# Low-bit selection matrices of a graph kernel laid out in pairs of items and compared with two operands

## The chip, the cores and the metric

The kernel runs on 1 core of one Trainium2 chip. The metric is the device time of one execution in microseconds (us). VectorE is DVE in the profile, ScalarE is ACT, GpSimd is POOL, SyncE is SP, and TensorE is PE (matmul) and PEld (weight load).

## The reference

Four graph layers work on 3125 nodes of 128 features and 100000 edges (`src`, `dst`, sorted by `dst`), each followed by a residual and a normalisation. The first takes a segment maximum, the second a weighted segment sum, the third (three rounds) a sum weighted by a softmax over each node's edges, the fourth the same with four heads. What this case touches is the maximum of the first layer and the sums of the second and third:

```python
# layer 1
diff = h[src] - h[dst]
seg_max = jax.ops.segment_max(diff, dst, num_segments=n)
# layers 2 and 3 (msgs: rows of src times one number for each edge)
lap = jax.ops.segment_sum(msgs, dst, num_segments=n)
z_neighbor = jax.ops.segment_sum(z_src * alpha[:, None], dst, num_segments=N)
```

## The kernel before

**Tiles.** The edges are 784 tiles of 128 (`TILES`), handled as 49 iterations (`ITERS`) of 16 tiles (`U`), each in 4 groups of 4 tiles (`NG`, `G`).

**The maximum pass** (`_max_pass`, L1059) runs once. GpSimd gathers, for each tile, 128 rows of the node table with one indirect DMA (`_gathers`, L711; the issue is L724) into a ring of 16 tiles. It may refill a group's place when PE has turned the group that was there (`rows_turned`). PE turns four tiles into PSUM (L1200), VectorE runs the scan of maxima over them (L1143), PE turns the result back (L1208), ScalarE copies it (L1183) and SP stores it (L1096). ScalarE also stages the next indices (`_stage`, L748). Beside the scans of each group 0, VectorE does pieces of other work for iterations 0 to 30 (`_work_build` and `_work_read`, L969 and L1011; L979, L982, L1028 to L1031 and others), among it the tables `key16` and `lo_s`, 2400 entries wide (L1018, L1020).

**Items and their matrices.** The edges are also seen as 2400 items (`ITEMS`) of up to 128 edges, one edge on each partition. An item needs two matrices of ones and zeros: `lo_hot`, 128 x 128, which marks the low 7 bits of each edge's source, and `hi_hot`, 128 x 50 (`HIREL`), which marks its high bits and its place. `_hot_build` (L1047) makes them for 20 items (`HOT`) at a time, behind the scans of groups 1 to 3 from iteration 9 on: 120 groups. `lo_hot` is made by 20 one-operand comparisons of 128 elements (L1054), each with a row of numbers `iota_l` against one column of `lo_s`, and lies item after item. `hi_hot` is made by one two-operand comparison of 1000 elements (L1055) and lies in pairs of items: the same column of items n and n + 1 stands side by side, so that the innermost two elements of both inputs are adjacent. SP stores both to memory (`keep_pairs`, L1099; `l_d` by L1102, `m_d` by L1104), and `pairs_kept` guards the buffers.

**The pair passes** (`_pair_pass`, L1282) run four times: once in the second layer, three times in the third. Each reads all 2400 items in 60 chunks of 40 (`CI`) into two buffers (L1301, L1305). VectorE multiplies `hi_hot` by three bf16 parts of the edge weights into `me` (L1341, three instructions of 2000 elements a chunk), also in pairs. PE then does for each item and part one matmul (L1399), with the item's `lo_hot` as weights and 50 columns of `me`, read with a step of 4 bytes. ScalarE copies ten items at a time to `mix` (L1367), and PE multiplies the node rows by `mix` in f32 (L1415). GpSimd writes the sums to the nodes (L1448).

Every stage ends with its block; the next begins when its engines are done. The third layer's logits and softmax lie between the pair passes, and the fourth layer has gathers of its own (L724 again) and no pair pass.

Of the kernel before, what the change touches and what calls it, by code (L numbers as in the profile page):

```python
# [82 lines left out]
CB = CI // HOT  # L83
WORK_I = NPIECE + NT + 1
# [33 lines left out]
class Kernel:  # L118
# [430 lines left out]
    def edge_work(self):  # L549

        self.code16 = self.sb("code16", [CT, PARTS, CH, P], BF16)
        self.lo16_c = self.sb("lo16_c", [CT, CH, P], BF16)
        self.tile16 = self.sb("tile16", [CT, 2, CH, P], BF16)
        self.dst16 = self.sb("dst16", [CT, 2, CH, P + 1], BF16)
        self.first_i, self.next_i, self.first_n, self.next_n = (
            self.sb(n, [CT, CH]) for n in ("first_i", "next_i", "first_n", "next_n"))
        self.node_p = self.sb("node_p", [P, NT])
        self.key16, self.lo_s = self.sb("key16", [P, ITEMS], BF16), self.sb("lo_s", [P, ITEMS])
        by_b = lambda v: v.rearrange("(p j) -> p j", p=P)
        by_c = lambda v: v.rearrange("(c t e) -> t c e", c=CH, t=CT)  # L560
        with self.scope():
            self._edge_structure(by_b, by_c)
# [388 lines left out]
    def max_pass(self, table):  # L951

        with self.scope():
# [5 lines left out]
            self.lo_hot, self.hi_hot = self.sb("lo_hot", [P, HOT_G, HOT, P], BF16), self.sb("hi_hot", [P, HOT_G, HOT // 2, HIREL, 2], BF16)  # L959
            self.iota_l, self.iota_c = self.sb("iota_l", [P, P], BF16), self.sb("iota_c", [P, HIREL, 2], BF16)  # L960
# [86 lines left out]
    def _hot_build(self, dve, i, g):  # L1047
# [4 lines left out]
        for n in range(HOT):  # L1052
            here = bass.ds((i * HOT_G + g - 1) * HOT + n, 1)
            v.tensor_scalar(self.lo_hot[:, g - 1, n], self.iota_l[:], self.lo_s[:, here], None, ALU.is_equal)  # L1054
# [4 lines left out]
    def _max_pass(self, table, item_i):  # L1059
# [4 lines left out]
        with nc.Block() as block:  # L1064
# [6 lines left out]
            def _(dve):  # L1071
                v.memset(scan[:], -BIG)
                v.memset(self.go[:, 0:1], 0.0)
                v.tensor_copy(self.iota_l[:], self.iota_w[:, 0:P])
# [9 lines left out]
        with nc.Block() as block:  # L1084
# [4 lines left out]
            def _(sp):  # L1089
# [9 lines left out]
                def keep_pairs(i, g):  # L1099
# [3 lines left out]
                                 self.lo_hot[:, g - 1].rearrange("p n l -> p (n l)")).then_inc(self.pairs_kept[g].sem, 16)  # L1103
# [163 lines left out]
    def pair_pass(self, shares_d, rows, spare=None):  # L1267

        with self.scope():  # L1270
            self.e3 = self.sb("e3", [P, PARTS, ITEMS], BF16)
            sb = self.sb
            self.lo_hot, self.hi_hot = sb("lo_hot", [P, 2, CI, P], BF16), sb("hi_hot", [P, 2, CI // 2, HIREL, 2], BF16)
# [8 lines left out]
    def _pair_pass(self, shares, rows):  # L1282
# [11 lines left out]
        with nc.Block() as block:  # L1294
            @block.sync
            def _(sp):
                for ch in range(NCH):
# [7 lines left out]
                    sp.dma_start(lo_hot[:, s].rearrange("p n c -> p (n c)"),  # L1305
# [70 lines left out]
            def _(pe):  # L1376
# [9 lines left out]
                def build(g, a, before=None, done=None):  # L1386

                    for c in range(CPG):
# [4 lines left out]
                        for b in range(BPC):  # L1393
                            pe.wait_ge(self.bank_read.sem, read0 + 1 + g * BPG + c * BPC + b)
                            for n in range(BI):
                                at = b * BANK + n * HIREL
                                item = b * BI + n
                                for part in range(PARTS):
                                    last = nc.tensor.matmul(ps[:, at:at + HIREL], lo_hot[:, s, item, :], me[:, s, part, item // 2, :, item % 2],  # L1399
# [850 lines left out]
```

## Time and profile before

| | |
|---|---|
| median of 3 runs | 5416.52 us (5406.11 to 5424.2) |
| the profiled execution | 5414.84 us |
| its span | 5413.1 us |
| busy PE, PEld | 3396.1 us (63%), 2837.2 us (52%) |
| busy DVE | 3604.1 us (67%) |
| busy ACT, POOL | 1226.9 us (23%), 2066.2 us (38%) |
| granted PE clock, mean | 0.768 of full speed |
| DMA, mean over the span | 192 GB/s |

Shares of the span say little here, as the stages have different bounds; each stage has to be read by itself. A stretch row gives for each engine its busy time and, in brackets, the number of instructions. A row of a group gives what the engine did, how often, its busy time in all, the mean of one, and the idle time of the engine just before such instructions with what ended it. "Issue" is idle time for which the profile shows nothing that was waited for.

### The profile page before, as it was taken

Reading aid. Unit: us, or ns where it says so; the run is one execution under the profiler, and the core shown is the slowest. Engines: PE = TensorE matmul, PEld = TensorE weight load, DVE = VectorE, ACT = ScalarE, POOL = GpSimd, SP = SyncE. Lnnn points to the kernel's source line nnn. Section 1 sums busy time; section 2 is a strip of 40 time slices with the busy share of each in tenths; the row PEclk is TensorE's granted clock in tenths of the full one; section 3 lists DMA queues with packets and bytes.
Section 4 is the critical chain, followed back from the end, with each engine's and each line's share of the span. In section 5 each row is a group of like instructions: output and inputs, shape, how many; then the busy total and the mean of one; then the engine's idle time right before and its main releaser. Section 6 shows DMA issues by size and latency. Waiting matters only on the chain. (4 is left out here: it accounts for less than half of the span.)

```text
span 5413.1 us, 121565 instructions
## 1 busy us (share of the span) xinstructions
PE 3396.1 (63%) x45122; PEld 2837.2 (52%) x45123; DVE 3604.1 (67%) x7791; ACT 1226.9 (23%) x1757; POOL 2066.2 (38%) x2007
## 2 busy tenths in 40 slices
PE   1554444325599556699775997749992666109991
PEld 0343333323599532699524997319981555108881
DVE  3579998763655459655397553876542999548885
ACT  0111111102366200466202663006650000000000
POOL 0677777760211020111101111211112777777772
PEclk9765555558799878799897998879995555559995
DMA  3468888860577248677395774857762777444441
GB/s 65 107 169 253 257 260 273 264 200 3 204 281 283 84 137 214 220 277 287 111 263 176 282 280 146 228 165 284 280 220 59 224 221 221 149 123 129 122 119 48
DMA packets 466847, 1040.10 MB, mean 192 GB/s; under 512 B 77241, under 2 KB 252559, under 8 KB 435544
## 3 DMA queue, kind: packets, MB, share of 16 engines
q1 hardware_dynamic: 384632, 882.78, 50.0%
q0 software_dynamic: 63968, 119.13, 8.7%
q10 hardware_dynamic: 17856, 32.51, 1.6%
q8 instruction: 303, 4.96, 0.4%
q14 instruction: 88, 0.72, 0.0%
HBM read 815.09 MB, written 223.99 MB: 192 GB/s over the span
## 5 line engine op out<-in xcount | busy, mean ns | idle before, releaser
L724 POOL DMA_INDIRECT rows<-table,idx_now x1568 | 1577.1, 1006 | 521.6 <-issue 455.9
L1341 DVE TENSOR_TENSOR me<-hi_hot,e 128x2000 bf16<-128x2000 bf16 x720 | 820.7, 1196 | 631.9 <-DMA hi_hot<-m_d 503.9
L1367 ACT COPY mix<-ps 128x500 f32<-128x500 f32 x960 | 952.4, 1152 | 771.0 <-PE ps L1399 768.6
L1399 PEld LDWEIGHTS ps<-me,lo_hot 128*128 128x128 bf16 x28800 | 779.8, 96 | 83.4 <-DVE me L1341 44.7
L1399 PE MATMUL ps<-me,lo_hot 128*128 128x50 bf16 x28800 | 786.7, 186 | 53.4 <-DVE me L1341 40.8
L1415 PE MATMUL ps<-mix,y 128*128 128x240 f32 x3000 | 645.9, 369 | 2.0 <-ACT mix L1367 1.1
L1415 PEld LDWEIGHTS ps<-mix,y 128*128 128x128 f32 x3000 | 556.1, 190 | 36.4 <-ACT mix L1367 1.7
L1448 POOL DMA_INDIRECT agg<-by_item,to_node x120 | 157.4, 1312 | 1036.9 <-ACT by_item L1358 1000.9
L1054 DVE TENSOR_SCALAR lo_hot<-iota_l,lo_s 128x128 bf16<-128x128 bf16 x2400 | 410.6, 285 | 0.0
L1200 PE MATMUL ps<-ident,rows 128*128 128x128 f32 x784 | 201.7, 408 | 326.1 <-DMA rows<-table,idx_now 325.8
L1740 DVE SCALAR_TENSOR_TENSOR prod<-hi_b,hi_p,ps 96x784 bf16<-96x784 bf16 x384 | 391.6, 1020 | 8.1 <-DMA hi_b<-hi_d 5.6
L1561 PE MATMUL ps<-u,lo_hot 128*128 128x100 bf16 x2352 | 252.7, 273 | 213.2 <-DVE hi_mask L1584 212.5
L1208 PE MATMUL ps<-ident,scan 128*128 128x128 f32 x784 | 202.3, 410 | 251.9 <-DVE scan L1143 251.8
L1143 DVE TENSOR_TENSOR_SCAN scan<-mask,scan,ps 128x512 f32<-128x512 bf16 x196 | 249.6, 1273 | 158.6 <-PE ps L1200 156.7
L1200 PEld LDWEIGHTS ps<-ident,rows 128*128 128x128 f32 x784 | 141.2, 211 | 369.7 <-DMA rows<-table,idx_now 225.8
L748 ACT COPY idx_now<-idx_a 128x4 int32 (+1 forms) x392 | 75.8, 195 | 1069.0 <-DMA rows<-table,idx_now 982.3
L1183 ACT COPY back<-ps 128x512 f32<-128x512 f32 x196 | 114.9, 586 | 887.6 <-PE ps L1208 887.6
L1755 PE MATMUL ps<-prod,row_sel 96*128 96x392 bf16 x768 | 225.8, 381 | 126.6 <-DVE prod L1740 124.9
L1208 PEld LDWEIGHTS ps<-ident,scan 128*128 128x128 f32 x784 | 149.1, 215 | 284.4 <-DVE scan L1143 262.7
L1442 POOL DMA_INDIRECT share_rows<-al_d,tile_i x60 | 65.8, 1097 | 593.0 <-POOLq L180 549.2
L1561 PEld LDWEIGHTS ps<-u,lo_hot 128*128 128x128 bf16 x2352 | 171.7, 120 | 222.6 <-issue 222.6
L910 DVE TENSOR_SCALAR ind<-iota_w,rel_a 128x256 f32<-128x256 f32 x784 | 245.8, 375 | 58.2 <-PE ps L812 50.6
(383 smaller groups left out, 4695.0 us busy)
## 6 DMA issues: line engine op xcount, KB each, us to landing
lo_hot<-l_d SPq DMA_DIRECT2D x240, 1280.0 KB
hi_hot<-m_d SPq DMA_DIRECT2D x240, 500.0 KB, 6.4
l_d<-lo_hot SPq DMA_DIRECT2D x120, 640.0 KB, 4.0
lo_b<-lo_d SPq DMA_DIRECT2D x192, 392.0 KB, 6.4
hi_b<-hi_d SPq DMA_DIRECT2D x192, 294.0 KB, 5.3
scan_d<-back SPq DMA_DIRECT2D x196, 256.0 KB, 3.6
ahead<-rows ACTq DMA_DIRECT2D x124, 256.0 KB
early<-ahead SPq DMA_DIRECT2D x124, 256.0 KB, 2.7
```

The costliest lines, as they stand in the source:

```text
L724: nc.gpsimd.indirect_dma_start(out=self.rows[:, t, :], out_offset=None, in_=table, in_offset=bass.IndirectOffsetOnAxis(ap=self.idx_now[:, ...
L910: last = nc.vector.tensor_scalar(ind, self.iota_w[:], self.rel_a[:, col], None, ALU.is_equal)
L1054: v.tensor_scalar(self.lo_hot[:, g - 1, n], self.iota_l[:], self.lo_s[:, here], None, ALU.is_equal)
L1143: v.tensor_tensor_scan(out=scan[:, g % 2, :], data0=self.mask[:, g, :], data1=ps[:, (g % 2) * BANK:(g % 2 + 1) * BANK], initial=scan[:, (g ...
L1200: last = nc.tensor.transpose(ps[:, at:at + P], self.rows[:, g * G + k, :], self.ident[:])
L1208: last = nc.tensor.transpose(ps[:, at:at + P], scan[:, g % 2, k * P:(k + 1) * P], self.ident[:])
L1341: last = v.tensor_tensor(me[:, s, n], hi_hot[:, s], self.e3[:, n, ch * CI:(ch + 1) * CI].rearrange("p (n t) -> p n t", t=2).unsqueeze(2).t ...
L1367: nc.scalar.copy(mix[:, g % 2, :, :, b * BI:(b + 1) * BI].rearrange("p h r i -> p i h r"), ps[:, at:at + BI * HIREL].rearrange("p (i h r) ...
L1399: last = nc.tensor.matmul(ps[:, at:at + HIREL], lo_hot[:, s, item, :], me[:, s, part, item // 2, :, item % 2], start=part == 0, stop=part ...
L1415: last = nc.tensor.matmul(ps[:, y_at(a):y_at(a) + REL * GI], rows[:, h, :], mix[:, a, h].rearrange("p r i -> p (r i)"), start=h == 0, stop ...
L1561: nc.tensor.matmul(ps[:, at:at + ku * NT], self.lo_hot[:, h, c], u3[:, n].rearrange("p k i -> p (k i)"), start=n == 0, stop=n == 2)
L1740: v.scalar_tensor_tensor(out=prod[:, p % 2], in0=hi_b[:, s, p % 2, :].rearrange("p (h c) -> p h c", h=2), scalar=self.hi_p[0:PH, 0:1], in1 ...
```

## The change

`lo_hot` takes the layout in pairs too: column l of items n and n + 1 stand side by side. Twenty one-operand comparisons of 128 elements become two two-operand comparisons (`SPLIT` is 5 pairs, 5 x 128 x 2 = 1280 elements each). `iota_l` therefore holds each number twice, and `lo_s` becomes bf16, since it is now an operand and no longer a scalar for each partition. The stores and loads move the same bytes. PE reads the weights of an item with a step of two bf16 elements, 4 bytes.

```diff
--- before.py
+++ after.py
@@ -81,6 +81,7 @@
 HOT_G = NG - 1
 HOT = 20
 CB = CI // HOT
+SPLIT = 5
 WORK_I = NPIECE + NT + 1
 assert (ITERS - HOT_I0) * HOT_G * HOT == ITEMS
 LATE_INDEX = 8 * FARIDX
@@ -555,7 +556,7 @@
         self.first_i, self.next_i, self.first_n, self.next_n = (
             self.sb(n, [CT, CH]) for n in ("first_i", "next_i", "first_n", "next_n"))
         self.node_p = self.sb("node_p", [P, NT])
-        self.key16, self.lo_s = self.sb("key16", [P, ITEMS], BF16), self.sb("lo_s", [P, ITEMS])
+        self.key16, self.lo_s = self.sb("key16", [P, ITEMS], BF16), self.sb("lo_s", [P, ITEMS], BF16)
         by_b = lambda v: v.rearrange("(p j) -> p j", p=P)
         by_c = lambda v: v.rearrange("(c t e) -> t c e", c=CH, t=CT)
         with self.scope():
@@ -956,8 +957,8 @@
             self.back = self.sb("back", [P, NG, G, D])
             self.mask = self.sb("mask", [P, NG, G * P], BF16)
             self.hot = self.sb("hot", [CT, CH, PIECE + 1], BF16)
-            self.lo_hot, self.hi_hot = self.sb("lo_hot", [P, HOT_G, HOT, P], BF16), self.sb("hi_hot", [P, HOT_G, HOT // 2, HIREL, 2], BF16)
-            self.iota_l, self.iota_c = self.sb("iota_l", [P, P], BF16), self.sb("iota_c", [P, HIREL, 2], BF16)
+            self.lo_hot, self.hi_hot = self.sb("lo_hot", [P, HOT_G, HOT // 2, P, 2], BF16), self.sb("hi_hot", [P, HOT_G, HOT // 2, HIREL, 2], BF16)
+            self.iota_l, self.iota_c = self.sb("iota_l", [P, P, 2], BF16), self.sb("iota_c", [P, HIREL, 2], BF16)
             self.tile_w = self.sb("tile_w", [P, ITEMS + 1])
             self.at_most, self.equal = (self.sb(n, [P, P]) for n in ("at_most", "equal"))
             self.item_p, self.last_f = self.sb("item_p", [P, NGI]), self.sb("last_f", [P, NT])
@@ -1049,9 +1050,10 @@
 
         v = self.nc.vector
         at = bass.ds((i * HOT_G + g - 1) * HOT, HOT)
-        for n in range(HOT):
-            here = bass.ds((i * HOT_G + g - 1) * HOT + n, 1)
-            v.tensor_scalar(self.lo_hot[:, g - 1, n], self.iota_l[:], self.lo_s[:, here], None, ALU.is_equal)
+        for n in range(0, HOT // 2, SPLIT):
+            here = bass.ds((i * HOT_G + g - 1) * HOT + 2 * n, 2 * SPLIT)
+            v.tensor_tensor(self.lo_hot[:, g - 1, n:n + SPLIT], self.iota_l[:].unsqueeze(1).to_broadcast([P, SPLIT, P, 2]),
+                            self.lo_s[:, here].rearrange("p (n t) -> p n t", t=2).unsqueeze(2).to_broadcast([P, SPLIT, P, 2]), ALU.is_equal)
         v.tensor_tensor(self.hi_hot[:, g - 1], self.iota_c[:].unsqueeze(1).to_broadcast([P, HOT // 2, HIREL, 2]),
                         self.key16[:, at].rearrange("p (n t) -> p n t", t=2).unsqueeze(2).to_broadcast([P, HOT // 2, HIREL, 2]),
                         ALU.is_equal).then_inc(self.pairs_made.sem, 1)
@@ -1071,7 +1073,7 @@
             def _(dve):
                 v.memset(scan[:], -BIG)
                 v.memset(self.go[:, 0:1], 0.0)
-                v.tensor_copy(self.iota_l[:], self.iota_w[:, 0:P])
+                v.tensor_copy(self.iota_l[:], self.iota_w[:, 0:P].unsqueeze(2).to_broadcast([P, P, 2]))
                 v.tensor_copy(self.iota_c[:], self.iota_w[:, 0:HIREL].unsqueeze(2).to_broadcast([P, HIREL, 2]))
                 dve.wait_ge(self.pool_done.sem, made + 1)
                 self.link(dve, v.tensor_copy(self.item_p[:], item_i[:]))
@@ -1100,7 +1102,7 @@
                     n = i * HOT_G + g - 1
                     sp.wait_ge(self.pairs_made.sem, pairs0 + 1 + n)
                     sp.dma_start(self.l_d[:, bass.ds(n * (HOT * P), HOT * P)],
-                                 self.lo_hot[:, g - 1].rearrange("p n l -> p (n l)")).then_inc(self.pairs_kept[g].sem, 16)
+                                 self.lo_hot[:, g - 1].rearrange("p n l t -> p (n l t)")).then_inc(self.pairs_kept[g].sem, 16)
                     sp.dma_start(self.m_d[:, bass.ds(n * (HOT * HIREL), HOT * HIREL)],
                                  self.hi_hot[:, g - 1].rearrange("p n l t -> p (n l t)")).then_inc(self.pairs_kept[g].sem, 16)
 
@@ -1270,7 +1272,7 @@
         with self.scope():
             self.e3 = self.sb("e3", [P, PARTS, ITEMS], BF16)
             sb = self.sb
-            self.lo_hot, self.hi_hot = sb("lo_hot", [P, 2, CI, P], BF16), sb("hi_hot", [P, 2, CI // 2, HIREL, 2], BF16)
+            self.lo_hot, self.hi_hot = sb("lo_hot", [P, 2, CI // 2, P, 2], BF16), sb("hi_hot", [P, 2, CI // 2, HIREL, 2], BF16)
             self.me = sb("me", [P, 2, PARTS, CI // 2, HIREL, 2], BF16)
             self.mix = sb("mix", [P, 2, NT, REL, GI])
             self.merged = sb("merged", [P, 2, REL, GI])
@@ -1302,7 +1304,7 @@
                                  self.m_d[:, ch * CI * HIREL:(ch + 1) * CI * HIREL]).then_inc(self.m_in[s].sem, 16)
                     if ch >= 2:
                         sp.wait_ge(self.bank_built.sem, built0 + BPC * (ch - 1))
-                    sp.dma_start(lo_hot[:, s].rearrange("p n c -> p (n c)"),
+                    sp.dma_start(lo_hot[:, s].rearrange("p n c t -> p (n c t)"),
                                  self.l_d[:, ch * CI * P:(ch + 1) * CI * P]).then_inc(self.l_in[s].sem, 16)
 
             @block.vector
@@ -1396,7 +1398,7 @@
                                 at = b * BANK + n * HIREL
                                 item = b * BI + n
                                 for part in range(PARTS):
-                                    last = nc.tensor.matmul(ps[:, at:at + HIREL], lo_hot[:, s, item, :], me[:, s, part, item // 2, :, item % 2],
+                                    last = nc.tensor.matmul(ps[:, at:at + HIREL], lo_hot[:, s, item // 2, :, item % 2], me[:, s, part, item // 2, :, item % 2],
                                                             start=part == 0, stop=part == PARTS - 1)
                             last.then_inc(self.bank_built.sem, 1)
                         if ch < NPIECE - 1:
```

## Rows read from the trace of the kernel before

**Rows 1.** Stretches, maximum pass: us, PE, PEld, DVE, ACT, POOL, clock, DMA, GB/s
```profile
365.00:820.00 455.00, 204.32 (x1002) 163.53 (x1002) 451.90 (x1866) 59.12 (x174) 344.82 (x355) 0.52 0.84 256
820.00:1180.00 360.00, 138.96 (x568) 110.77 (x568) 299.00 (x1207) 48.47 (x139) 266.05 (x273) 0.52 0.85 265
```

**Rows 2.** Groups by line, 365-1180 us: count | busy, mean ns | idle
```profile
L724 POOL DMA_INDIRECT rows<-table,idx_now x627 | 611.0, 974 | 193.4 <-issue 189.4 <-PE ps L1200 2.7 <-ACT idx_now L748 1.2
L1054 DVE TENSOR_SCALAR lo_hot<-iota_l,lo_s 128x128 bf16<-128x128 bf16 x2400 | 410.6, 285 | 0.0
L1143 DVE TENSOR_TENSOR_SCAN scan<-mask,scan,ps 128x512 f32<-128x512 bf16 x158 | 201.0, 1272 | 60.3 <-PE ps L1200 59.2 <-DVE last_n L1162 0.5
...
L1055 DVE TENSOR_TENSOR hi_hot<-iota_c,key 128x1000 bf16<-128x1000 bf16 x120 | 80.1, 668 | 0.0
```

**Rows 3.** Timeline, POOL and DVE, maximum pass: start us, us, engine, line
```profile
368.66 1.04 POOL L724 DMA_INDIRECT rows<-table,idx_now  x1 [0.30 <-issue]
...
1001.53 0.95 POOL L724 DMA_INDIRECT rows<-table,idx_now  x1 [0.30 <-issue]
1002.78 1.51 POOL L724 DMA_INDIRECT rows<-table,idx_now  x1 [0.30 <-issue]
...
1002.81 0.67 DVE L1055 TENSOR_TENSOR hi_hot<-iota_c,key 128x1000 bf16<-128x1000 bf16 x1
...
1008.36 1.52 POOL L724 DMA_INDIRECT rows<-table,idx_now  x1 [0.30 <-issue]
...
1008.39 0.67 DVE L1055 TENSOR_TENSOR hi_hot<-iota_c,key 128x1000 bf16<-128x1000 bf16 x1
...
1013.49 0.67 DVE L1055 TENSOR_TENSOR hi_hot<-iota_c,key 128x1000 bf16<-128x1000 bf16 x1
...
1013.94 1.03 POOL L724 DMA_INDIRECT rows<-table,idx_now  x1 [0.30 <-issue]
...
1159.10 1.04 POOL L724 DMA_INDIRECT rows<-table,idx_now  x1 [0.30 <-issue]
...
1165.28 3.32 DVE L1054 TENSOR_SCALAR lo_hot<-iota_l,lo_s 128x128 bf16<-128x128 bf16 x20
...
1166.68 0.99 POOL L724 DMA_INDIRECT rows<-table,idx_now  x1 [0.30 <-issue]
```

**Rows 4.** A stretch of the first pair pass, columns as in rows 1
```profile
1600.00:1800.00 200.00, 197.41 (x4126) 188.08 (x4123) 106.53 (x107) 120.91 (x131) 28.11 (x20) 1.00 0.74 270
```

**Rows 5.** Timeline of PE, first pair pass: one chunk cold, one warm
```profile
1406.65 4.64 PEld L1399 LDWEIGHTS ps<-me,lo_hot 128*128 128x128 bf16 x120 [6.97 <-DVE me L1341]
...
1717.58 3.29 PEld L1399 LDWEIGHTS ps<-me,lo_hot 128*128 128x128 bf16 x120
...
1720.96 3.54 PEld L1415 LDWEIGHTS ps<-mix,x 128*128 128x128 f32 x18
```

**Rows 6.** Groups of the page, pair passes, columns as in rows 2
```profile
L1341 DVE TENSOR_TENSOR me<-hi_hot,e 128x2000 bf16<-128x2000 bf16 x720 | 820.7, 1196 | 631.9 <-DMA hi_hot<-m_d 503.9 <-PE ps L1399 125.3 <-DVE e L798 2.2
...
L1399 PEld LDWEIGHTS ps<-me,lo_hot 128*128 128x128 bf16 x28800 | 779.8, 96 | 83.4 <-DVE me L1341 44.7 <-issue 12.7
```

**Rows 7.** Timeline of DVE and POOL, first pair pass
```profile
1701.60 3.42 DVE L1341 TENSOR_TENSOR me<-hi_hot,e 128x2000 bf16<-128x2000 bf16 x3 [2.71 <-DMA hi_hot<-m_d]
...
1702.87 1.92 POOL L1448 DMA_INDIRECT agg<-z,to_node  x1 [16.59 <-ACT z L1358]
```

**Rows 8.** Timeline, end of the maximum pass
```profile
1167.98 0.98 POOL L724 DMA_INDIRECT rows<-table,idx_now  x1 [0.30 <-issue]
...
1172.22 1.11 PE L1200 MATMUL ps<-ident,rows 128*128 128x128 f32 x4 [3.57 <-DMA rows<-table,idx_now]
...
1174.11 1.27 DVE L1143 TENSOR_TENSOR_SCAN scan<-mask,scan,ps 128x512 f32<-128x512 bf16 x1
...
1175.30 3.31 DVE L1054 TENSOR_SCALAR lo_hot<-iota_l,lo_s 128x128 bf16<-128x128 bf16 x20
```

**Rows 9.** DMA issues: KB each, median us to landing
```profile
l_d<-lo_hot SPq DMA_DIRECT2D x120, 640.0 KB, 4.0
```

## The prediction

> **What bounds the kernel now.** The table of the stages comes first, because the change touches two of them only: the pass that makes the matrices of low bits and of high bits, once, beside the running maxima (the "maximum pass"; low bits at line 1054), and the four passes that read them back (the "pair passes", line 1399). In the first, from 365 to 1180 us, two engines look full [rows 1]: VectorE is busy 451.90 of 455 us in the first part and 299.00 of 360 in the second. GpSimd shows 344.82 and 266.05, so it seems the freer one. The grouped rows of the same stretch correct that [rows 2]. Its 627 gathers took 611.0 us, and of the 193.4 us of idle time before them 189.4 went to "issue"; only 3.9 us went to a wait for another engine. 611.0 + 193.4 = 804.4 us of 815: GpSimd issues one gather after the other all the time, 0.94 us plus a gap of 0.30 us, a step of 1.25 us undisturbed [rows 3]. 627 x 1.25 = 784 us; what is above it, 20.6 us, is lost in some way. The queue of gathers, not VectorE, sets the length of this stage. VectorE's 17.4 us of room in [rows 2], 60.3 us of idle time before the scans, says the same.
>
> In the pair passes PE is the bound: 197.41 of 200 us are busy [rows 4]. A chunk of 40 items is 120 pairs of weight load and matmul in 3.29 us, 27.4 ns a pair, and then 17 or so f32 matmuls in 3.5 us [rows 5]. There is no slack there: a nanosecond on each of the 28800 weight loads [rows 6] is 28.8 us of kernel time.
>
> **Part 1, fewer instructions on VectorE.** Today 20 comparisons a group, 2400 in all, cover 410.6 us [rows 2], 3.42 us a group. The new instruction has the form of line 1055 (16-bit operands, two inputs with broadcast, pairs innermost), 668 ns for 1000 elements [rows 2]; line 1341, the same form, takes 1196 ns for 2000 [rows 6]. That is 0.528 ns an element, so 5 x 128 x 2 = 1280 elements take 668 + 280 x 0.528 = 816 ns. Three of line 1341 in a row take 3.42 us [rows 7], so each starts about 0.08 us before the last one ends: 0.74 us a step, 1.48 us a group. VectorE saves 410.6 - 120 x 1.48 = 233 us of work. The register operations of the loop go too. Almost nothing of this reaches the end, as GpSimd's queue covers it. What does: (a) GpSimd's waits for others, 3.9 us in [rows 2], most of them the gap of 0.3 us that it has anyway; I found one real wait of 1.4 us and some parts of a microsecond, and take -1.5 us. (b) The tail. After the last gather (1167.98) come scan, low bits and high bits, and their stores [rows 8]. The last low-bit run is 3.31 us and becomes 1.56: -1.8 us. Its scan starts at 1174.11, 0.8 us after the transpose that ends at 1173.33, since VectorE is still busy: -0.8 us. Sum of (a) and (b): -4 us.
>
> **Part 2, what the new instructions do to GpSimd.** Look at the gathers beside line 1055 [rows 3]. The gather of 1002.78 takes 1.51 us where its neighbours take 0.95; the two-operand comparison runs from 1002.81 to 1003.48. At 1008.36 it is 1.52 beside one that ends at 1009.06. At 1013.94 it is 1.03 beside one that ends at 1014.16. Each time the gather ends 0.82 us after the comparison did. So a gather wants something about 0.12 us after its start, and if a two-operand comparison is running it waits until that instruction ends. [Rows 7] show it with three long ones back to back: the gather of 1702.87 meets the second (about 1702.74 to 1703.94), takes 1.92 us, and ends 0.85 us after it; it is let in between two instructions, and the third does not hold it. Beside the run of line 1054 a gather takes 0.95 (1001.53) to 0.99 us (1166.68) [rows 3]. This is what will be paid for: each group of low bits goes from 20 short holds to 2 of 0.82 us.
>
> The working, in the time of one group: holds from 0 to 0.82, 0.74 to 1.56, and 1.48 to 2.15 (line 1055, as now). A request falls anywhere in the first 1.25 us. Below 0.82 (66%) it waits 0.41 us on average, and the next comes 1.24 us after the release, at 2.06, and waits 0.09. Above (34%) it waits until 1.56, 0.53 us on average, and the next is free. 0.66 x 0.50 + 0.34 x 0.53 = 0.51 us, times 120 groups = 61 us. By the same method line 1055 alone costs today 0.67 x 0.67 / 2 / 1.25 = 0.18 us a group, 21.5 us. Going through the stage gather by gather (first 368.66, last 1159.10, [rows 3]), 54 of the 120 held one up, for 12 us together, 0.57 of that; VectorE is nearly full and so runs in step with GpSimd, and often misses it. Gathers in the run of line 1054 lose 7 us together, and the chain of line 982 (a comparison beside the picking of nodes), which stays, 2 us: 12 + 7 + 2 is the 20.6 us above. The 7 us go. So part 2 is between 61 x 0.57 - 19 = +16 us and 61 - 19 = +42 us. I take +32, nearer to the upper end, as VectorE no longer runs full and the point where a scan starts then moves with the arrival of gathers rather than with GpSimd's step.
>
> The row says that only the instruction under way holds a gather, for its length, and that the short one-operand ones cost 7 us in all. The Trainium skill (SBUF — State Buffer, on the port pair shared by VectorE and GpSimd) says that the pair is an exclusive lock, held for a full instruction by a VectorE instruction in a two-port mode or with two SBUF inputs, and that descriptor writing on GpSimd stops meanwhile; by it this change trades many short locks for few long ones. The trace agrees on the two-operand ones (1.51 us in place of 0.95).
>
> **Part 3, PE reads its weights with a step of 4 bytes.** No weights of the trace are read so. From below: nothing, since the other operand of the same matmul, `me`, is read with that very step now, 50 columns in each 27.4 ns [rows 5], and the columns alone are 50 / 2.4 = 20.8 ns at the granted clock of 1.00 [rows 4]; a gain is left out, because the same 128 columns are loaded. From above: the load takes twice its share, 27.4 ns more on each of 28800, +789 us. A narrower clue: while the clock was still low after a pause, 120 pairs took 4.64 us [rows 5], 38.7 ns a pair, so the pair stretches with the clock as its matmul does and the load has some room under it. I take 0, by the row of the same bytes read by the same engine. 
>
> **Part 4, the rest together, 0.** `lo_s` in bf16: its five copies of line 1020 read PSUM as before, and values up to 127 are exact. `iota_l` with twice the elements is one copy, once. The stores of `l_d` move 640 KB each as before [rows 9], and the loads as much as before; SP passes the same waits and issues. The order of VectorE is the same, its wait for `pairs_kept` comes up to 1.9 us sooner after the scan, where the stores of the same buffer are 20 us old and land in 4.0 us [rows 9]: no wait.
>
> **Sum.** -4 + 32 + 0 + 0 = +28 us on the profiled execution of 5414.8 us (its span is 5413.1), which is 2 us below the median of the three times, 5416.5. I forecast 5443 us, 0.5% slower. About 0.3% (16 us) is what a measurement of this kernel can tell from no change.
>
> **Rivals.**
> 1. *The holds rarely meet a gather, and the freed work counts* (the other side). Place: the same stage. If scan starts happen to fall so that the three holds sit between requests, all 20.6 us that gathers lose now come back except line 982's 2 us, and the 4 us of part 1: 5415 - 19 - 4 = 5392 us. It decides if part 2 comes out below -12 us, that is if a group of gathers loses less than 0.06 us to the three holds (120 x 0.06 = 7, and 7 - 19 = -12). For it: VectorE's phase follows GpSimd's, and today's cost is only 0.57 of the average. Against it: the holds cover 2.15 us in a row and requests come each 1.25 us, so at least one request of every group always falls in them. Chance 0.07. More than 23 us cannot be won, since the gathers' own 784 us remain.
> 2. *Both effects cancel.* The short holds of line 1054 cost more than I could see, or requests fall late in each hold: part 2 costs 0 to +18 us, and the kernel takes about 5423 us. For it is the lower end of part 2, +16, with the 4 us of part 1 against it. Chance 0.23. If each of the 20 one-operand comparisons held the gathers for the 0.17 us that it adds to its run, they would cost 20 x 0.17 x 0.17 / 2 / 1.25 = 0.23 us a group, 28 us that now go: 61 - 21.5 - 28 - 4 = +8 us, 5423 us. The trace has 7 us for them, not 28. The Trainium skill's rule of the lock (SBUF — State Buffer) makes one-operand instructions in a two-port mode hold for their whole length, and so speaks for this rival.
> 3. *PE's stepped weights cost time.* Any 1 ns a pair is 28.8 us, and the full doubling gives 5443 + 789 = 6232 us. For it: no room on PE [rows 4]. Against: the moving operand. Chance 0.06.
> 4. *The change does nothing to VectorE*, as the new instruction runs at half my rate (1280 elements in 1.35 us): then holds are longer and the cost is about twice, +75 us, 5490 us. Against it is line 1055, the same form. Chance 0.03.
>
> The forecast itself has 0.61. Faster by more than 0.3%: 0.08; within: 0.22; slower: 0.70. The range has to hold part 2's two ends, half of rival 2, and some room above for holds that meet two gathers more often: 5408 to 5484 us. Rivals 1, 3 and 4 lie mostly outside it.
>
> **What would show it.** In the changed profile: line 1054 has 240 instructions of about 816 ns, VectorE's busy time is some 230 us lower, and its idle time before line 1143 is longer by about as much. Line 724 in the same stretch has a mean above 974 ns, near 1.03 us, with gathers of 1.2 to 1.7 us beside line 1054, and still "issue" before nearly all. The stage ends about 28 us later; everything after it keeps its length, and line 1399 still takes 3.2 to 3.3 us for 120. It is wrong if line 724's mean falls, if a group of gathers waits for PE or ACT, or if line 1399's run of 120 has grown.

## The result, and the profile after

The changed kernel takes 5475.0 us (median of 4 runs, 5466.8 to 5479.8), against 5412.8 us for the kernel before on the same chip: ratio 1.0111, 95% interval 1.0088 to 1.0134. The profiled execution took 5477.4 us, its span is 5475.6 us, 62.5 us more than before. The forecast was +28 us (5443), with a range of 5408 to 5484: the direction came, at 2.2 times the size.

The stretches of the maximum pass, columns as in [rows 1]; the stage is longer, so the second stretch ends at 1240:

```profile
365.00:820.00 455.00, 188.79 (x936) 158.88 (x936) 319.44 (x653) 54.95 (x162) 356.25 (x325) 0.55 0.78 237
820.00:1240.00 420.00, 153.19 (x634) 122.59 (x634) 219.37 (x262) 52.65 (x153) 312.60 (x304) 0.53 0.81 250
```

The groups by line of the same pass, columns as in [rows 2] (L725 is the gather, L1145 the scan, L1055 the low-bit and L1057 the high-bit comparison):

```profile
L725 POOL DMA_INDIRECT rows<-table,idx_now x628 | 669.8, 1067 | 191.4 <-issue 174.6 <-PE ps L1202 10.1 <-ACT idx_now L749 6.7
L1145 DVE TENSOR_TENSOR_SCAN scan<-mask,scan,ps 128x512 f32<-128x512 bf16 x159 | 203.3, 1278 | 326.3 <-PE ps L1202 326.1
L1055 DVE TENSOR_TENSOR lo_hot<-iota_l,lo_s 128x1280 bf16<-128x1280 bf16 x240 | 184.5, 810 | 0.0
L1057 DVE TENSOR_TENSOR hi_hot<-iota_c,key 128x1000 bf16<-128x1000 bf16 x120 | 80.8, 673 | 0.0
```

Against [rows 2], the low-bit comparisons fall from 410.6 to 184.5 us and the idle time before the scans rises from 60.3 to 326.3: VectorE got all that it was to get, and has no use for it. GpSimd's gathers and the gaps before them rise from 804.4 to 861.2 us, +56.8, all of it in the mean of a gather (974 to 1067 ns); the gaps are 2 us less. The last gather starts at 1223.99 in place of 1167.98 [rows 8], and the stage that follows begins 56.2 us later (1239.99 in place of 1183.75). The rest is in the pair passes, whose four lengths (first weight load of L1401 to the start of the last matmul of the node product) sum to 1645.5 us against 1635.1.

Timeline of VectorE and GpSimd, in the loop part (iterations 31 to 48), columns as in [rows 3]:

```profile
1003.72 1.28 DVE L1145 TENSOR_TENSOR_SCAN scan<-mask,scan,ps 128x512 f32<-128x512 bf16 x1 [1.56 <-PE ps L1202]
...
1004.91 1.53 DVE L1055 TENSOR_TENSOR lo_hot<-iota_l,lo_s 128x1280 bf16<-128x1280 bf16 x2
1004.99 1.54 POOL L725 DMA_INDIRECT rows<-table,idx_now  x1 [0.30 <-issue]
1006.37 0.67 DVE L1057 TENSOR_TENSOR hi_hot<-iota_c,key 128x1000 bf16<-128x1000 bf16 x1
1006.83 1.02 POOL L725 DMA_INDIRECT rows<-table,idx_now  x1 [0.30 <-issue]
```

This is the forecast's picture: the first comparison runs from 1004.91 to about 1005.7, the gather of 1004.99 ends 0.8 us later, at 1006.53. In the part whose iterations are written out (9 to 30) there is another one:

```profile
365.84 1.53 DVE L1055 TENSOR_TENSOR lo_hot<-iota_l,lo_s 128x1280 bf16<-128x1280 bf16 x2
366.58 2.20 POOL L725 DMA_INDIRECT rows<-table,idx_now  x1 [0.30 <-issue]
367.30 0.67 DVE L1057 TENSOR_TENSOR hi_hot<-iota_c,key 128x1000 bf16<-128x1000 bf16 x1
...
369.08 1.53 DVE L1055 TENSOR_TENSOR lo_hot<-iota_l,lo_s 128x1280 bf16<-128x1280 bf16 x2
369.09 2.92 POOL L725 DMA_INDIRECT rows<-table,idx_now  x1 [0.30 <-issue]
370.53 0.67 DVE L1057 TENSOR_TENSOR hi_hot<-iota_c,key 128x1000 bf16<-128x1000 bf16 x1
```

The gather of 369.09 would be let in at 369.9 if only the instruction under way held it, and would last 1.6 us. It ends at 372.01, 0.81 us after the high-bit comparison ends (371.20): it was held through all three.

To put a number on this I took each gather, its time above 0.945 us, and the VectorE instruction that runs 0.12 us after the gather's start. Before, 18.5 us went in this way: 54 gathers met a high-bit comparison and lost 12.1, those beside low-bit comparisons lost 3.9, lines 979 and 982 cost 2.5. (The 20.6 us of the prediction are the time above a step of 1.25 us, another measure.) After, 123 gathers meet a low-bit comparison and lose 70.2 us, 68 meet a high-bit one and lose 5.1, line 983 costs about 1: 76.3 us in all. That is 57.8 more; less the 2 us of gaps it is the whole +56. Of the 70.2 us, the loop part (from 846 us on) has 21.5 (0.39 us for each of 55), the written-out part 48.7 (0.72 for each of 68). In the written-out part 23 gathers last 1.94 to 2.93 us, and all 23 are let in only after the high-bit comparison. What they spent past the end of the comparison that they met is 22.4 us.

One thing goes with it. All 23 came in groups whose scan VectorE had begun without idle time before it, with work waiting behind it. Of the 78 gathers that met a low-bit comparison where VectorE had been idle before the scan, none was held past the next end. Without idle time 23 others were let in at the next end, so this is a condition and not yet a rule.

The page's rows for the weight load and matmul of the pairs, columns as in [rows 6]:

```profile
L1401 PEld LDWEIGHTS ps<-me,lo_hot 128*128 128x128 bf16 x28800 | 790.0, 98 | 81.8 <-DVE me L1343 44.9
L1401 PE MATMUL ps<-me,lo_hot 128*128 128x50 bf16 x28800 | 796.6, 187 | 50.8 <-DVE me L1343 41.6
```

96.5 ns became 97.6 (printed as 96 and 98), and a chunk of 120 pairs takes 3.34 to 3.35 us where it took 3.29 to 3.30 [rows 5], 0.4 ns a pair:

```profile
1774.27 3.34 PEld L1401 LDWEIGHTS ps<-me,lo_hot 128*128 128x128 bf16 x120
```

### The profile page after: what moved, and what is told of

Read it like the earlier page. It is cut to its first block and busy times, and to the rows that moved or that the text cites. A ratio compares the mean times of both kernels' runs of the same rounds, so it can differ in the third digit from the quotient of the medians.

```text
span 5475.6 us, 118433 instructions
## 1 busy us (share of the span) xinstructions
PE 3383.6 (62%) x45122; PEld 2847.4 (52%) x45123; DVE 3386.3 (62%) x5631; ACT 1246.3 (23%) x1757; POOL 2121.4 (39%) x2007
## 5 line engine op out<-in xcount | busy, mean ns | idle before, releaser
L725 POOL DMA_INDIRECT rows<-table,idx_now x1568 | 1635.2, 1043 | 519.8 <-issue 438.4
L1369 ACT COPY mix<-ps 128x500 f32<-128x500 f32 x960 | 971.9, 1181 | 764.0 <-PE ps L1401 762.1
L1401 PEld LDWEIGHTS ps<-me,lo_hot 128*128 128x128 bf16 x28800 | 790.0, 98 | 81.8 <-DVE me L1343 44.9
L1401 PE MATMUL ps<-me,lo_hot 128*128 128x50 bf16 x28800 | 796.6, 187 | 50.8 <-DVE me L1343 41.6
L1145 DVE TENSOR_TENSOR_SCAN scan<-mask,scan,ps 128x512 f32<-128x512 bf16 x196 | 250.6, 1278 | 424.4 <-PE ps L1202 423.4
L1757 PE MATMUL ps<-prod,row_sel 96*128 96x392 bf16 x768 | 213.4, 363 | 143.6 <-DVE prod L1742 142.9
L813 PE MATMUL ps<-early,ind 128*128 128x128 f32 x1984 | 248.2, 280 | 15.4 <-DVE early L919 14.5
L813 PEld LDWEIGHTS ps<-early,ind 128*128 128x128 f32 x1984 | 230.4, 191 | 29.9 <-issue 28.6
L1767 PE MATMUL ps<-lo_hot,u 128*96 128x392 bf16 x768 | 219.4, 371 | 24.2 <-DVE lo_hot L1730 21.4
```

Source lines behind the costliest of these rows:

```text
L725: nc.gpsimd.indirect_dma_start(out=self.rows[:, t, :], out_offset=None, in_=table, in_offset=bass.IndirectOffsetOnAxis(ap=self.idx_now[:, ...
L813: last = nc.tensor.matmul(ps[:, bass.ds(w * P + half * P, D)], ind, rows[k], start=False, stop=True, skip_group_check=True)
L1145: v.tensor_tensor_scan(out=scan[:, g % 2, :], data0=self.mask[:, g, :], data1=ps[:, (g % 2) * BANK:(g % 2 + 1) * BANK], initial=scan[:, (g ...
L1369: nc.scalar.copy(mix[:, g % 2, :, :, b * BI:(b + 1) * BI].rearrange("p h r i -> p i h r"), ps[:, at:at + BI * HIREL].rearrange("p (i h r) ...
L1767: last = nc.tensor.matmul(ps[0:PH, at:at + HALF], stationary, lo_hot[:, p % 2, h * HALF:(h + 1) * HALF], start=True, stop=True)
```

## The experiments

All ran in five rounds beside the kernel before. In two of them (e1, e2) PE takes other columns as weights, so the sums of the pair passes are those of other numbers.

**e1, the stepped read alone.** The kernel before, and PE reads every second element of its unpaired matrix:

```diff
-lo_hot[:, s, item, :]
+lo_hot[:, s, item // 2 * 2:item // 2 * 2 + 2, :].rearrange("p n (c t) -> p (n c) t", t=2)[:, :, item % 2]
```

> The kernel before, with one edit: PE reads the low-bit weights of an item with a step of 4 bytes out of the unpaired matrix, so the sums of the pair passes are wrong numbers; every instruction, transfer and wait is as before. Theory H (holds): the maximum pass is as before, 815 us from 365 us on, its gathers 0.974 us on average. Theory S (the stepped read has a small price, the +6 us seen in the four pair passes of the changed kernel): 120 pairs of load and matmul take about 3.33 us for 3.29, +6 to +8 us in all, about 5420. Rival N (the step is free, the pair passes differ by the DMA's timing): within 2 us of the kernel before. Rival F (the step is what costs, all of it): +60 us.

Measured: 1.0025 (1.0014 to 1.0035). The maximum pass is that of before (gathers 611.0 us, gaps 193.1, last gather 1167.81). Weight loads of the pairs:

```profile
L1399 PEld LDWEIGHTS ps<-me,lo_hot 128*128 128x128 bf16 x28800 | 788.9, 98 | 82.8 <-DVE me L1341 46.0
```

The pair passes sum to 1642.2 us, 7 more than before, and a warm chunk takes 3.34 to 3.35 us as in the changed kernel. Over 28800 pairs 0.4 ns would be 11.5 us. The sums of the pair passes alone are a blunter witness: over all profiles of this case the nine with the stepped read have 1640.7 to 1646.6 us, the four without 1632.6 to 1639.5, and the means are 8 apart. The step costs some 8 to 11 us: small, but not nothing. (The span of this execution is 12.5 us longer; 7 of it lie between the pair passes, where nothing was changed, so differences of that size there mean nothing.)

**e2, all but the stepped read.** The changed kernel, and PE reads 128 adjacent elements:

```diff
-lo_hot[:, s, item // 2, :, item % 2]
+lo_hot[:, s].rearrange("p n c t -> p (n c t)")[:, item * P:(item + 1) * P]
```

> The changed kernel with its two-operand comparisons and its pair layout, but PE reads 128 adjacent elements as weights (out of the paired matrix, so wrong numbers in the sums). H: the maximum pass keeps its +56 us. S: the pair passes give their 6 to 8 us back, about 5467 to 5469. N: 5473 to 5475. F: back to 5413.

Measured: 1.011 (1.0091 to 1.0129). The weight loads are back at 96 ns (779.6 us) and the pair passes at 1632.5; the last gather starts at 1215.78, with 61.3 us lost beside low-bit comparisons. So the two effects are apart in the profile, by stage; the whole times cannot tell them apart, as this ratio is that of the changed kernel (1.0111). Between its last gather and that of the changed kernel are 8 us, and 18 gathers were held to the end of the run where there it was 23: so much can differ between two profiles with the same maximum pass.

**e3, one long comparison.** `SPLIT = 10`: one of 2560 elements, 1467 ns.

> The changed kernel with one comparison of 2560 elements in place of two of 1280 (1.49 us). H: the same VectorE work minus 0.08 us a group, but a gather that meets it waits up to 1.4 us: a group loses about 0.75 us in place of 0.61, and more where VectorE has a backlog; the kernel takes 5490 to 5515 us. Rival V (what costs is the amount of two-operand elements, or their memory traffic, not the length of one instruction): 5475, no change.

Measured: 1.0169 (1.0149 to 1.019). 126 gathers met it and lost 98.5 us, 0.782 us each; the last gather starts at 1245.95. A longer instruction holds longer, as forecast. Here too 22 gathers, all in the written-out part and behind a scan without idle time before it, were held through the high-bit comparison as well, and lost 33.7 of the 98.5 us.

**e4, ten short comparisons.** `SPLIT = 1`: 256 elements, 281 ns. If only the instruction under way holds a gather, this must be cheap.

> The changed kernel with ten comparisons of 256 elements (about 0.275 us each, 2.0 us a group). H: a gather waits at most 0.27 us where only the instruction under way holds it: a group loses about 0.3 us in place of 0.61, and the kernel takes 5430 to 5445 us. If a hold is kept over the whole run wherever VectorE has a backlog of ready instructions (theory B), the groups 1 of iterations 9 to 30 still lose over 1 us each, and 5445 to 5460 us result. Rival V: 5475, or more for the added instructions.

Measured: 1.0229 (1.0211 to 1.0247), the slowest of all. 178 gathers lost 130.7 us, 0.734 each, and the last starts at 1287.82. Its timeline, VectorE and GpSimd:

```profile
626.10 2.08 DVE L1055 TENSOR_TENSOR lo_hot<-iota_l,lo_s 128x256 bf16<-128x256 bf16 x10
626.35 1.03 POOL L725 DMA_INDIRECT rows<-table,idx_now  x1 [0.30 <-issue]
627.68 1.90 POOL L725 DMA_INDIRECT rows<-table,idx_now  x1 [0.30 <-issue]
628.10 0.67 DVE L1057 TENSOR_TENSOR hi_hot<-iota_c,key 128x1000 bf16<-128x1000 bf16 x1
...
629.88 2.08 DVE L1055 TENSOR_TENSOR lo_hot<-iota_l,lo_s 128x256 bf16<-128x256 bf16 x10
629.89 3.47 POOL L725 DMA_INDIRECT rows<-table,idx_now  x1 [0.31 <-issue]
631.88 0.67 DVE L1057 TENSOR_TENSOR hi_hot<-iota_c,key 128x1000 bf16<-128x1000 bf16 x1
```

The gather of 629.89 ends at 633.36, 0.81 us after the high-bit comparison: it was held over eleven instructions with ten ends between them. That of 626.35 was let in at the next end, with eight low-bit comparisons still to come. So my rule, and this expectation, fall. Of the gathers of this run that met a low-bit comparison, 83 were held to the end of the whole run and lost 126.6 us, 51 were let in at the next end and lost 4.2, the rest lost nothing, and none was let in at an end between. What decides was the open question.

**e5, the low-bit comparison reads PSUM.** The layout of before, one comparison of 2560 elements whose first operand is the row of numbers in f32 in PSUM bank 5, 2798 ns. The rival was that any long VectorE instruction holds.

```diff
+v.tensor_tensor(self.lo_hot[:, g - 1], self.ps[:, 5 * BANK:5 * BANK + P].unsqueeze(1).to_broadcast([P, HOT, P]),
+                self.lo_s[:, at].unsqueeze(2).to_broadcast([P, HOT, P]), ALU.is_equal)
```

> The kernel before with its unpaired layout, but the 20 comparisons of a group are one two-operand comparison of 2560 elements whose first operand, the row of numbers, lies in PSUM in f32 (bank 5, free by then); lo_s is bf16. By the row of an f32 PSUM operand (800 elements in 0.98 us) it takes about 2.8 us. Theory H, in the form that an instruction with two SBUF inputs holds the gathers: this one holds none, though it is twice as long as the longest so far; only the high-bit comparison does, and the gathers lose 10 to 20 us as in the kernel before: 5400 to 5416 us. Rival L (any long VectorE instruction holds them): a group loses over 1.2 us, 5550 us or more.

Measured: 0.9989 (0.9979 to 0.9999). No gather is held beside it; the high-bit comparisons, still from SBUF, held 55 for 14.5 us. Neither length nor the two operands as such hold GpSimd. The run changed the element type and the rate too (1.1 ns an element in place of 0.57), so that a fast form of the comparison might be what holds; line 982 of the kernel before speaks against it. It has two SBUF inputs and takes 347 ns for 128 elements, and 27 of the 30 gathers that meet it are lengthened, by 2.2 us in all. The Trainium skill (SBUF — State Buffer, on the shared port pair) names just this condition, an instruction with two SBUF inputs against a GpSimd operation that reads SBUF (the gather reads `idx_now`), and the run agrees: 0 us lost at 2798 ns.

**e6, both comparisons read PSUM.** As e5, and `iota_c` comes from the same bank.

> The same, and the high-bit comparison of 1000 elements takes its numbers from PSUM too (about 1.2 us for 0.67). H: nothing in the hot groups holds a gather, of the 20.6 us lost some 2 to 5 stay (line 982's chain, and a wait where VectorE lags); VectorE's work per iteration is about that of before. 5392 to 5402 us, faster than both kernels. If VectorE's longer instructions make it the bound of iterations 9 to 30, it shows as waits of the gathers for PE, and 5400 to 5420 us. Rival L: 5600 us.

Measured: 0.9966 (0.9953 to 0.9978), 5404.2 us, faster than both kernels. Its groups by line in the maximum pass, then a stretch of its timeline:

```profile
L724 POOL DMA_INDIRECT rows<-table,idx_now x628 | 594.7, 947 | 198.9 <-issue 194.6 <-PE ps L1201 2.1 <-ACT idx_now L748 2.1
L1052 DVE TENSOR_TENSOR lo_hot<-ps,lo_s 128x2560 bf16<-128x2560 f32 x120 | 335.7, 2798 | 0.0
```

```profile
999.59 2.80 DVE L1052 TENSOR_TENSOR lo_hot<-ps,lo_s 128x2560 bf16<-128x2560 f32 x1
1000.27 0.94 POOL L724 DMA_INDIRECT rows<-table,idx_now  x1 [0.30 <-issue]
1001.53 0.94 POOL L724 DMA_INDIRECT rows<-table,idx_now  x1 [0.31 <-issue]
1002.30 1.19 DVE L1054 TENSOR_TENSOR hi_hot<-ps,key 128x1000 bf16<-128x1000 f32 x1
1002.78 0.94 POOL L724 DMA_INDIRECT rows<-table,idx_now  x1 [0.30 <-ACT idx_now L748]
```

No gather that meets one of the comparisons takes over 0.96 us. The gain is 11.5 us at the last gather (1156.48), not the 18.5 lost before, since VectorE now falls behind in iterations 9 to 30 and GpSimd waits 7.5 us for it.

**e7, a wait between.** The changed kernel, and in iterations 9 to 30 VectorE waits for its own semaphore after each low-bit comparison, so that the next one does not stand ready:

```diff
-            v.tensor_tensor(self.lo_hot[:, g - 1, n:n + SPLIT], ...
+            last = v.tensor_tensor(self.lo_hot[:, g - 1, n:n + SPLIT], ...
+            if apart:
+                self.link(dve, last)
```

> The changed kernel with a semaphore wait of VectorE on its own comparison after each of the two, in iterations 9 to 30 only (where the code is written out), so that no comparison lies ready behind another. Theory B (where several two-operand instructions are ready one behind the other, the gather gets in only behind the last): the 23 gathers of 1.9 to 2.9 us in that part go, and a group there loses about 0.45 us for 0.75: 15 to 22 us less than the changed kernel, 5453 to 5460 us. Without B: no change, or a few us more for the waits.

Measured: 1.0097 (1.0082 to 1.0113). In that part no gather lasts over 1.61 us, where 23 had lasted 1.94 to 2.93, and a gather that meets a low-bit comparison loses 0.41 us, where it lost 0.72. But the next one now meets the high-bit comparison (53, 16.4 us, against 29 and 2.2), and the last gather starts only 10 us earlier, 1213.69, where 15 to 22 were expected. The time missed its range too, 5472.8 us, and its ratio cannot be told from the changed kernel's; the holds are what this run shows.

**e8, one-operand comparisons into the paired layout.** 20 of 128 elements, written with a step of two.

> The changed layout and PE's stepped read, but the low bits made by the 20 one-operand comparisons of before, which write every second element of the paired matrix. H: no long hold from them, the gathers lose about 20 us as before. The stepped read keeps its 10 us. VectorE's comparisons may get slower by the stepped output, and VectorE is full in iterations 9 to 30 already: at 0.035 us more for each it would be late by 2 us an iteration and cost up to 25 us, seen as waits of the gathers and not as holds. 5423 us if the comparison keeps its length, up to 5450 if not. Rival F (the paired layout itself costs the +60): 5475.

Measured: 1.0124 (1.0109 to 1.014), outside the expectation. The step costs VectorE 79 us (489.3 against 410.6, 311 ns against 285), it becomes the bound of iterations 9 to 30, and GpSimd waits 64 times, 25 us in all; high-bit comparisons held some 80 gathers for 32 us, where it was 12. Gathers beside the stepped one-operand comparisons lose 13.5 us, where beside the unstepped ones of before they lost 3.9: so one-operand comparisons are not free either, and less so with a step. By its time alone the run would fit rival F, 5475; the profile puts the loss in waits and holds, and e10 refutes F.

```profile
L1055 DVE TENSOR_SCALAR lo_hot<-iota_l,lo_s 128x128 bf16<-128x128 bf16 x2400 | 489.3, 311 | 0.0
```

**e9, ten short comparisons with waits.** e4 with the wait of e7: the sharpest pair, as e4 without waits was the worst.

> The changed kernel with ten low-bit comparisons of 256 elements (SPLIT = 1), each ended by a wait on its own semaphore in iterations 9 to 30, as before with the two of 1280. Theory K (a gather's request is let in when VectorE has no further comparison ready, so that ready instructions are held through one behind another): in the written-out part, where the ten comparisons without waits held gathers for 0.734 us each, the request is now let in after the comparison under way, 0.281 us at most; gathers that meet low-bit comparisons lose under 0.2 us each, none of them lasts over 1.7 us, and the last gather, at 1287.8 us without the waits, starts near 1225 to 1250; the loop part from iteration 31 on, unchanged, still has gathers of 3.47 us. Theory O (the lock is let go late after any short instruction, wait or no wait): the written-out part still has losses near 0.7 us each, and the last gather starts at 1280 us or later. Time by K about 5480 to 5510 us, by O 5540.

Measured: 1.011 (1.0089 to 1.0131), 5476.8 us, with the last gather at 1208.22, both a little better than expected. In the part with waits 177 gathers meet low-bit comparisons and lose 7.4 us, 0.042 each (e4: 102, 72.3 us, 0.709 each), and none is held past the next end. The same instructions without waits, from iteration 31 on, lose 36.2 us and still have gathers of 3.47 us. (e4 lost 58.4 us there, with 37 gathers held to the end of the run; here it was 25.) A stretch of the part with waits:

```profile
628.00 3.20 DVE L1055 TENSOR_TENSOR lo_hot<-iota_l,lo_s 128x256 bf16<-128x256 bf16 x10
628.24 0.95 POOL L725 DMA_INDIRECT rows<-table,idx_now  x1 [0.30 <-issue]
629.49 0.94 POOL L725 DMA_INDIRECT rows<-table,idx_now  x1 [0.30 <-issue]
630.74 0.96 POOL L725 DMA_INDIRECT rows<-table,idx_now  x1 [0.30 <-issue]
```

The ten take 3.20 us in place of 2.08, and three gathers pass them unhindered.

**e10, the waits everywhere.** e9 with VectorE's loop over iterations 31 to 48 written out, so that the waits stand in it too.

> As the run before (ten low-bit comparisons of 256 elements, each ended by a wait), but VectorE's part of iterations 31 to 48 is written out too, so that the waits stand in all 120 groups. There, without waits, the low comparisons held 79 gathers for 36.2 us together; in the part with waits each hit cost 0.042 us. Theory K (a hold goes over to the next comparison only if that one stands ready) expects no gather over 1.7 us in the whole pass, under 5 us lost beside low comparisons from 820 us on, the last gather near 1208 - 32 = 1176 us, and 5435 to 5455 us. If it is something else in the loop (the register operations, or the place in the step) the last gather stays at 1200 us or later and the time near 5475.

Measured: 1.0035 (1.0021 to 1.0049), 5431.8 us, a little under the expected 5435. Groups by line in the maximum pass:

```profile
L725 POOL DMA_INDIRECT rows<-table,idx_now x627 | 619.9, 989 | 191.2 <-issue 178.3 <-PE ps L1204 11.9 <-ACT idx_now L749 0.9
L1055 DVE TENSOR_TENSOR lo_hot<-iota_l,lo_s 128x256 bf16<-128x256 bf16 x1200 | 347.2, 289 | 36.7
L1147 DVE TENSOR_TENSOR_SCAN scan<-mask,scan,ps 128x512 f32<-128x512 bf16 x159 | 202.6, 1274 | 72.7 <-PE ps L1204 72.5
```

No gather lasts over 1.39 us. 315 meet low-bit comparisons and lose 11.7 us; 38 meet high-bit ones and lose 13.3. The last gather starts at 1174.85: of the 56 us that the change cost in this stage, 49 are gone, with layout and data those of the changed kernel. The pair passes, at 1640.9, keep their share.

**e11, the high-bit comparison cut as well.** e10 with five comparisons of 200 elements and waits between.

> The run before with the high-bit comparison also cut, into five of 200 elements (about 0.25 us each) with a wait after each of the first four. The one of 1000 elements held 40 gathers for 14.2 us in the run with ten waits. By theory K these go too: at most 3 us are left beside high comparisons, the gathers' mean is near 0.96 us, the last gather starts near 1165 us and the time is 5425 to 5445 us: the changed layout would then cost only PE's stepped read, some 10 us. VectorE's work grows by about 0.7 us a group, 84 us, which its room before the scans covers except in the written-out iterations 9 to 30; waits of GpSimd for PE of up to 5 us can come there.

Measured: 1.0111 (1.0095 to 1.0126), missed. The holds go as expected (nothing measurable is lost beside high-bit comparisons), but the price of the waits was put too low: VectorE's idle time before scans is down to 21.3 us, and in iterations 9 to 30 GpSimd waits 68 times, 52.4 us beyond the usual gap; the last gather starts at 1210.58:

```profile
L725 POOL DMA_INDIRECT rows<-table,idx_now x626 | 604.6, 966 | 242.9 <-issue 238.6 <-PE ps L1209 4.3
```

Gathers of 966 ns in a queue that stands still. The profile calls those gaps "issue" too; that they are waits shows in their length, over 0.30 us, and in a VectorE without room.

## Why the prediction was right, and where it was short

The direction, the stage and the mechanism were right. The size was not: +28 us was forecast and +62 came, and the time lies in the range only by the room above that was left for longer holds. One sign of being wrong came true, the run of 120 of line 1399, which grew from 3.29 to 3.34 us.

**The bound** was read right: the queue of gathers, not VectorE's 452 of 455 us. 226 us less work on VectorE (predicted 233) gave nothing back. (The "17.4 us of room" beside it stands in no row; the idle time before the scans is 60.3.)

**Part 1, duration.** 810 ns against 816. VectorE's busy time fell by 218 us over the kernel.

**Part 1, the gain at the end (-4 us)** came to -2. Term (a) was about right: the gaps sum to 2.0 us less, forecast 1.5. Term (b), -2.6 us for the tail, did not come: from the last gather to the next stage it is 15.8 us before and 16.0 after. VectorE does finish 2.1 us sooner (the last high-bit comparison ends 9.2 us after the start of the last gather, before it was 11.2), but then the stores behind it are what is late. SyncE's issues of the last two groups now come on top of each other, and the last one ends 11.7 us after the last gather's start, before 12.1; it then takes 4.3 us to the stage's end, before 3.7. I had left SyncE's queue out of the tail.

**Part 2, the hold,** is the term that was mis-sized: +32 was taken, 51 for low plus high comparisons less the 19 that go, and the holds measured +58 (75.3 for both, 16.0 in place of the 19, and 1 or 2 less elsewhere). The step that failed is "it is let in between two instructions", drawn from three long instructions in [rows 7]: 23 gathers were held through two or three comparisons, 369.09 among them, and lost 22.4 us past the end of the first. Without these the low and high comparisons cost 52.9 us, against the 51 of the forecast: 0.45 us a group in the loop part (54 groups), where no hold went on, and 0.43 in the written-out part (66 groups). So the point taken between 0.57 of the uniform estimate and the whole of it was good, though it was chosen by judgement. e7, e9 and e10 show that a wait after each comparison ends the long holds; e4 shows that a hold can end at the next end with others ready, or go on to the end of the run.

**Part 3, the stepped weights,** was put at 0 and is +10 us by the lengths of the pair passes (7 in e1; 13 between the changed kernel and e2; 8 between the means of all profiles), +11.5 by the 0.4 ns of a pair in a warm chunk. "The other operand is read with this step" was a poor witness: it is 50 columns beside a load of 128, and says nothing on the load itself. Rival 3 with its 28.8 us a nanosecond was the right price list at 0.4 of a nanosecond. The Trainium skill (TensorE: Matmul & The Clock Gate, weight-path perf modes) gives the read pattern as "packed or strided" and states no price for the step; read as at no cost it was nearly right: 1.1 ns on 96.5.

**Part 4** held: the stores move what they did, and no wait for them appears at the scans.

**Rivals 1, 2 and 4** did not come. Rival 2's reason, short holds of the one-operand comparisons that cost more than seen, is spoken against by what gathers lose beside them before, 3.9 us by the count above, 7 by that of the prediction. In sum the stage's +56, with the 2 us of gaps already in it, and the pair passes' +10 make +66, against +62.5 measured; what lies between the pair passes is 3 us shorter, and the way from the stage to the first of them 1 us. Both are no more than what unchanged stretches differ by in e1.

## What to carry to other kernels

Before giving VectorE a faster form, look at who issues DMAs from GpSimd beside it: an instruction with both inputs in SBUF stops the gathers' issue, and a run of such instructions that stand ready can stop it for the whole run, 3.47 us in place of 0.94. One input in PSUM removes the hold at the price of a slower instruction; a wait on its own semaphore after each short instruction nearly removes it, as long as VectorE has the room (e10, and e11 where it had none). A path with no idle time (PE's pairs) needs a price for each access pattern: 0.4 of a nanosecond, 28800 times, was some 10 us.

## What the runs showed of the hardware that I had not expected

**A hold can go over from one ready instruction to the next, and then it lasts to the end of the run.** With ten comparisons of 281 ns, gathers in the written-out part lost 0.709 us each without waits and 0.042 with them. It is all or nothing: in e4 a gather was let in at the next end (51, as that of 626.35) or after the last of the eleven instructions (83), never between. Of the long comparisons only those behind a scan that VectorE had begun without idle time held a gather so, in the changed kernel (23), in e2 (18) and in e3 (22); with the short ones 46 of the 83 came after idle time, so that this is not the whole condition. Why a request is let in at the next end or only at the last is not settled; that waits end the long holds is shown. The Trainium skill (SBUF — State Buffer, on the shared port pair) gives the lock for one whole instruction; the 3.47 us of e4 are longer than that, and the measurement decides.

**Cutting an instruction into short ones can make it worse.** 2 x 810 ns cost 56 us in the stage, 1 x 1467 ns 78, 10 x 281 ns 120 (last gather against 1167.98).

**Operand sources.** 2560 elements with the first operand f32 in PSUM took 2798 ns and held nothing; with both in SBUF in 16 bits 1467 ns, and each gather that met it lost 0.78 us.
